# Routed experts computed on gathered rows of their own tokens instead of on all tokens

### Which function is being tuned?

```python
E, TOP_K, H, I, SI = 8, 2, 256, 176, 704
x = hidden_states.reshape(-1, H)                     # 2048 tokens
shared = (silu(x @ sw_gate) * (x @ sw_up)) @ sw_down
probs = softmax(x @ router_w.T)
top_w, top_i = top_k(probs, TOP_K)
top_w = top_w / sum(top_w)
combine = sum(one_hot(top_i, E) * top_w[..., None], axis=1)
h = silu(einsum('th,ehi->eti', x, w_gate)) * einsum('th,ehi->eti', x, w_up)
expert_out = einsum('eti,eih->eth', h, w_down)
routed = einsum('eth,te->th', expert_out, combine)
return routed + sigmoid(x @ shared_gate_w)[:, None] * shared
```

### What was edited?

The dense chunks keep only the shared expert (704 rows: 5 chunks of 128, and a sixth whose 64 gate rows and 64 up rows share one product), so 6 chunks for each of the four groups. For the routed experts, every token gets two places, sorted by expert, in a table of 39 tiles of 128 places (32 tiles' worth of token copies, and at most 7 tiles for the experts' unfilled last ones). GpSimd scatters the rows of the tokens to the places in HBM with 32 indirect transfers. After the 17th chunk's gate and up, a loop over the 39 tiles loads 128 rows, transposes them, splits them, multiplies with the weights of the tile's expert (its number is read into a register), transposes the hidden values, splits them, multiplies with the down weights and stores the tile to HBM. Then 32 indirect transfers bring each token's two rows back, and VectorE adds them to the residual with the routing weights while the remaining chunks of the shared expert run. The weights of all eight experts are loaded and split beforehand. Only the core of the diff is shown.

```diff
 GATES = E + 1
-CH = -(-(E * I + SI) // P)
-LAST = E * I + SI - (CH - 1) * P
+CH = -(-SI // P)
+LAST = SI - (CH - 1) * P
+IH = I // 2
...
-H_RING = 3
-assert (CH - 1) % H_RING != 0
+H_RING = 2
 RING = 4
+TOP_K = 2
+TILES = TOP_K * B * T // P + E - 1
+SPLIT = 15
+X_RING = 4
+O_RING = 4
+G_RING = 4
...
+            for g in range(GROUPS):
+                sp.wait_ge(scattered[g], GTT * TOP_K * 16)
+            sp.wait_ge(hl_done, SPLIT + UP)
+            BEHIND = X_RING + 2
+            for j in range(TILES + BEHIND):
+                if j < TILES:
+                    if j >= X_RING:
+                        sp.wait_ge(xt_mm, j - X_RING + 1)
+                    sp.dma_start(xg[:, j % X_RING, :], slots_x[j * P:(j + 1) * P, :]).then_inc(xg_in[j % X_RING], 16)
+                if j >= BEHIND:
+                    d = j - BEHIND
+                    sp.wait_ge(eo_done, d + 1)
+                    sp.dma_start(slots_o[d * P:(d + 1) * P, :], eo[:, d % O_RING, :]).then_inc(eo_out[d % O_RING], 16)
             for g in range(2 * GROUPS):
...
+            pool.wait_ge(blank_out, 3 * 16)
+            pool.wait_ge(xn_done, 2 * NT)
+            pool.wait_ge(pos_done, TOP_K)
+            for n in range(NT):
+                for k in range(TOP_K):
+                    pool.indirect_dma_start(slots_x[:, :], bass.IndirectOffsetOnAxis(ap=pos[k][:, n:n + 1], axis=0),
+                                            y[:, n, :], None).then_inc(scattered[n // GTT], 16)
+            for i in range(O_RING):
+                pool.wait_ge(eo_out[i], 16 * len(range(i, TILES, O_RING)))
+            for n in range(NT):
+                if n >= G_RING:
+                    pool.wait_ge(mix_done, TOP_K * (n - G_RING + 1))
+                for k in range(TOP_K):
+                    pool.indirect_dma_start(back[:, n % G_RING, k, :], None, slots_o[:, :],
+                                            bass.IndirectOffsetOnAxis(ap=pos[k][:, n:n + 1], axis=0))\
+                        .then_inc(back_in[n % G_RING], 16)
...
+                if SPLIT_AT <= s < SPLIT_AT + E:
+                    e = s - SPLIT_AT
+                    act.wait_ge(expert_in, 32)
+                    act.activation(wegh[:, :, e, :], wegl[:, :, e, :].bitcast(F32), ACT.Copy)
+                    act.activation(wedh[:, :, e, :], wedl[:, :, e, :].bitcast(F32), ACT.Copy).then_inc(weh_done, 1)
...
+            def routed():
+
+                for s in range(-3, TILES):
+                    j = s + 3
+                    if j < TILES:
+                        act.wait_ge(xt_mm, j + 1)
+                        if j >= 2:
+                            act.wait_ge(eg_mm, j - 1)
+                        act.activation(xgh[:, j % 2, :, :], bank[4][:, 0:D], ACT.Copy).then_inc(xgh_done, 1)
+                    j = s + 2
+                    if 0 <= j < TILES:
+                        act.wait_ge(eg_mm, j + 1)
+                        if j >= 2:
+                            act.wait_ge(eh_done, j - 1)
+                        act.activation(eg[:, j % 2, :], bank[5][:, 0:I], ACT.Silu).then_inc(eg_done, 1)
+                    j = s + 1
+                    if 0 <= j < TILES:
+                        act.wait_ge(eht_mm, j + 1)
+                        if j >= 2:
+                            act.wait_ge(eo_mm, j - 1)
+                        act.activation(ehh[:, j % 2, :, :], bank[0][0:IH, 0:2 * P], ACT.Copy).then_inc(ehh_done, 1)
+                    j = s
+                    if 0 <= j < TILES:
+                        act.wait_ge(eo_mm, j + 1)
+                        if j >= O_RING:
+                            act.wait_ge(eo_out[j % O_RING], 16 * (j // O_RING))
+                        act.activation(eo[:, j % O_RING, :], bank[2][:, 0:D], ACT.Copy).then_inc(eo_done, 1)
+
...
+            def route_slots():
+
+                wide_ = lambda a, shape: a.broadcast_to(shape)
+                dve.wait_ge(prefix_mm, 1)
+                dve.wait_ge(tables_in, 64)
...
+                then(dve.scalar_tensor_tensor(slot[:, :, :], wide_(first_e[:, :].unsqueeze(1), [P, NT, E]), float(P),
+                                              inside, ALU.mult, ALU.add))
+                for k in range(TOP_K):
+                    then(dve.tensor_tensor(slot_k[k][:, :, :], slot[:, :, :], rt[1 + k][:, :, :], ALU.mult))
+                    then(dve.tensor_reduce(pos_f[k][:, :], slot_k[k][:, :, :], AX_X, ALU.add))
+                    dve.tensor_copy(pos[k][:, :], pos_f[k][:, :]).then_inc(pos_done, 1)
+                then(dve.tensor_tensor(tiles_e[:, :], tiles_e[:, :], first_e[:, :], ALU.add))
+                then(dve.tensor_tensor(past[:, :, :], wide_(tiles_e[:, :].unsqueeze(1), [P, TILES, E]),
+                                       wide_(number[:, :].unsqueeze(2), [P, TILES, E]), ALU.is_lt))
+                then(dve.tensor_reduce(owner_f[:, :], past[:, :, 0:E - 1], AX_X, ALU.add))
+                dve.tensor_copy(owner[:, :], owner_f[:, :]).then_inc(owner_done, 1)
 
...
+                    b, r = k % 2, rows(k % CH)
+                    dve.wait_ge(silu_done, k + 1)
+                    if k >= 2:
+                        dve.wait_ge(hh_done, k - 1)
+                    if k % CH < CH - 1:
+                        dve.wait_ge(u_done, ups(k) + 1)
+                        up = bank[2 + b][0:r, :]
+                    else:
+                        up = bank[b][r:2 * r, :]
+                    dve.tensor_tensor(hf[0:r, b, :], up, act_g[0:r, b, :], ALU.mult).then_inc(hf_done, 1)
+                    dve.wait_ge(hh_done, k + 1)
+                    h = k % H_RING
                     dve.tensor_tensor(hl_[0:r, h, :], hf[0:r, b, :], hh_[0:r, h, :].bitcast(F32),
                                       ALU.subtract).then_inc(hl_done, 1)
...
+                if SPLIT_AT <= s < SPLIT_AT + E:
+                    e = s - SPLIT_AT
+                    dve.wait_ge(weh_done, e + 1)
+                    for h, l in ((wegh, wegl), (wedh, wedl)):
+                        ins = dve.tensor_tensor(l[:, :, e, :], l[:, :, e, :].bitcast(F32), h[:, :, e, :].bitcast(F32),
+                                                ALU.subtract)
+                    ins.then_inc(wel_done, 1)
+                if s == 0:
+                    route_slots()
+                if s == 2:
+                    route_weights(0)
+                if s == 3:
+                    route_weights(1)
+                if SPLIT <= s < SPLIT + NT // 2:
+                    mix(2 * (s - SPLIT))
+                    mix(2 * (s - SPLIT) + 1)
+                if s >= 0 and s % CH == CH - 1:
+                    add_group(s // CH)
...
+            def mix(n):
+
+                dve.wait_ge(back_in[n % G_RING], 16 * TOP_K * (n // G_RING + 1))
+                if n < CHUNKS // CH * GTT - 2 * GTT:
+                    dve.wait_ge(y3_done, n + 1)
+                for k in range(TOP_K):
+                    dve.scalar_tensor_tensor(y[:, n, :], back[:, n % G_RING, k, :], weight[k][:, n:n + 1], y[:, n, :],
+                                             ALU.mult, ALU.add).then_inc(mix_done, 1)
+                    dve.wait_ge(mix_done, TOP_K * n + k + 1)
 
...
             def add_group(g):
 
                 dve.wait_ge(d_done, g * CH + CH)
-                for j in range(2):
-                    part = y[:, bass.ds(g * GTT + 2 * j, 2), :]
-                    dve.tensor_tensor(part, bank[6 + j][:, :], part, ALU.add).then_inc(y3_done, 1)
...
+                dve.wait_ge(scattered[g], GTT * TOP_K * 16)
+                for j in range(GTT):
+                    n = g * GTT + j
+                    dve.scalar_tensor_tensor(y[:, n, :], bank[6 + j // 2][:, j % 2 * D:(j % 2 + 1) * D],
+                                             shared[:, n:n + 1], y[:, n, :], ALU.mult, ALU.add).then_inc(y3_done, 1)
+                dve.wait_ge(y3_done, g * GTT + GTT)
+
...
+            def routed():
+
+                for s in range(-3, TILES):
+                    j = s + 3
+                    if j < TILES:
+                        dve.wait_ge(xgh_done, j + 1)
+                        dve.tensor_tensor(xgl[:, j % 2, :, :], bank[4][:, 0:D].rearrange("p (c t) -> p c t", c=KC),
+                                          xgh[:, j % 2, :, :].bitcast(F32), ALU.subtract).then_inc(xgl_done, 1)
+                    j = s + 2
+                    if 0 <= j < TILES:
+                        dve.wait_ge(eg_done, j + 1)
+                        if j >= 2:
+                            dve.wait_ge(eht_mm, j - 1)
+                        dve.tensor_tensor(eh[:, j % 2, :], bank[5][:, I:2 * I], eg[:, j % 2, :], ALU.mult)\
+                            .then_inc(eh_done, 1)
+                    j = s + 1
+                    if 0 <= j < TILES:
+                        dve.wait_ge(ehh_done, j + 1)
+                        dve.tensor_tensor(ehl[:, j % 2, :, :], bank[0][0:IH, 0:2 * P].rearrange("p (c t) -> p c t", c=2),
+                                          ehh[:, j % 2, :, :].bitcast(F32), ALU.subtract).then_inc(ehl_done, 1)
```

(162 more changed lines are left out.)

266 lines of the change are left out of this document (134 added, 132 removed).

### What did one profiled run look like?

How to read it: one execution, slowest core, us unless ns; L and a number is a source line. 1 busy time by engine, 2 the same in 40 slices (tenths; PEclk the granted TensorE clock), 3 DMA queues, 4 the chain that set the end, 5 groups by cost and what they waited for, 6 DMA issues and landing times.

```text
span 1195.2 us, 21456 instructions
## 1 busy us (share of the span) xinstructions
PE 1132.2 (95%) x7572; PEld 1004.7 (84%) x7572; DVE 933.5 (78%) x2170; ACT 622.9 (52%) x1573; POOL 321.7 (27%) x257
## 2 busy tenths in 40 slices
PE   5899999999999999999888999998799999999997
PEld 4899999999999999999856888887477777777775
DVE  5999999999999999999887888788566454454554
ACT  4566666656666666666545654464454223232232
POOL 3343333334333243332261332332144000000000
PEclk8999999999999999999988999999899999999999
DMA  9110000000000000000001000000122000000000
GB/s 359 48 28 10 19 19 10 19 10 29 10 17 21 1 28 10 2 1 2 1 23 53 1 2 1 1 1 1 35 80 65 1 1 18 1 1 18 1 10 27
DMA packets 16349, 29.38 MB, mean 25 GB/s; under 512 B 2681, under 2 KB 7801, under 8 KB 15961
## 3 DMA queue, kind: packets, MB, share of 16 engines
q1 hardware_dynamic: 15524, 27.60, 7.0%
q10 hardware_dynamic: 720, 0.42, 0.1%
HBM read 25.91 MB, written 2.10 MB: 23 GB/s over the span
## 4 chain that ended last, share of the span: by engine, by line
PE 75%; DVE 14%; issue 6%; POOL 3%; ACT 1%; DMA 1%; SPq 0%; DVEq 0%; POOLq 0%; ACTq 0%
PE bank L1318 14%; PE bank L1319 14%; PE bank L1320 14%; PE bank L1642 9%; PE bank L1394 4%; PE bank L1346 4%; PE bank L1383 3%; PE bank L1504 3%; DVE rq L1051 2%; POOL qkr L598 2%; PE bank L1395 2%; PE bank L1345 2%; PE bank L1629 2%; DVE xs L1089 2%; PE bank L1481 2%
## 5 line engine op out<-in xcount | busy, mean ns | idle before, releaser
L598 POOL TENSOR_TENSOR qkr<-rcos,rsin 128x512 f32<-128x512 f32 x128 | 165.3, 1292 | 283.2 <-DVE rsin L958 283.2
L724 ACT ACTIVATE qkb<-bank,bqk 128x256 f32<-128x256 f32 x256 | 107.7, 472 | 177.7 <-PE bank L1320 177.7
L1318 PE MATMUL bank<-xh,wqkh 128*128 128x256 f32 x512 | 169.2, 330 | 12.2 <-POOL wqkl L570 12.2
L1320 PE MATMUL bank<-xl,wqkh 128*128 128x256 f32 x512 | 144.9, 283 | 0.0
L1319 PE MATMUL bank<-xh,wqkl 128*128 128x256 f32 x512 | 144.9, 283 | 0.0
L918 ACT ACTIVATE hh_<-hf 128x512 fp32r<-128x512 f32 (+1 forms) x68 | 43.1, 634 | 161.8 <-DVE hf L1246 153.4
L1242 DVE TENSOR_TENSOR gu_t<-bank,act_g 128x512 f32<-128x512 f32 (+1 forms) x68 | 47.0, 691 | 93.4 <-PE bank L1320 75.5
L1318 PEld LDWEIGHTS bank<-xh,wqkh 128*128 128x128 f32 x512 | 98.1, 192 | 15.8 <-issue 9.2
L1318 PE MATMUL bank<-xh,guh 128*128 128x512 f32 x272 | 107.8, 396 | 0.0
L1320 PE MATMUL bank<-xl,guh 128*128 128x512 f32 x272 | 107.1, 394 | 0.0
L1319 PE MATMUL bank<-xh,gul 128*128 128x512 f32 x272 | 106.9, 393 | 0.0
(11 more groups left out here) (222 smaller groups left out, 3368.0 us busy)
## 6 DMA issues: line engine op xcount, KB each, us to landing
guraw<-in_wgu SPq DMA_DIRECT2D x17, 256.0 KB, 2.6
qkraw<-in_wqk SPq DMA_DIRECT2D x16, 256.0 KB, 3.2
xraw<-in_xT SPq DMA_DIRECT2D x4, 512.0 KB, 8.1
vraw<-in_wv SPq DMA_DIRECT2D x8, 256.0 KB, 2.7
oraw<-in_wo SPq DMA_DIRECT2D x8, 256.0 KB, 2.9
y<-in_x SPq DMA_DIRECT2D x1, 2048.0 KB, 13.3
wox<-in_wox SPq DMA_DIRECT2D x1, 2048.0 KB, 19.5
dnraw<-in_wdn SPq DMA_DIRECT2D x16, 128.0 KB, 2.7
```

The costliest lines, as they stand in the source:

```text
L598: pool.tensor_tensor(qkr[:, k % 2, :, :], rcos[:, k % 2, :, :], rsin[:, k % 2, :, :], ALU.add).then_inc(rope_done, 1)
L724: ins = act.activation(qkb[:, k % 2, j, :], bQK[k % 2][:, j * T:(j + 1) * T], ACT.Identity, bias=bqk[:, bass.ds(col, 1)])
L1318: pe.matmul(dst, lh, rh, start=first, stop=False)
L1320: return pe.matmul(dst, lh, rl, start=False, stop=last)
```

### What were the times without the change?

| | |
|---|---|
| time, median of 3 runs | 1204.09 us (1198.96 to 1206.04) |
| time of the profiled execution | 1197.04 us |
| its span in the trace | 1195.2 us |
| TensorE matmul busy | 1132.2 us (95%) |
| VectorE busy | 933.5 us (78%) |
| ScalarE busy | 622.9 us (52%) |
| GpSimd busy | 321.7 us (27%) |
| TensorE's share of the chain that ended last | 75% |
| bytes read from and written to HBM | 25.91 MB, 2.10 MB |

### What was expected?

TensorE, busy all the time at the full clock, was taken to bound the feed-forward layer. The terms 225 - 139 - 10 - 14 - 6 = 56 us less gave 1148 us, with a range of 1105 to 1200 us.

### What happened to the run time?

New time over old: 0.9193, so faster.

The kernel after the change took 1105.82 us (median of 4 runs, 1097.25 to 1110.86), against 1201.53 us for the kernel before on the same chip (median of 4). The ratio is 0.9193, with a 95% interval of 0.9124 to 0.9263. It is faster by some 96 us.

A forecast was written before the change was run, and what follows sets the result against it.

The forecast's parts named there:

- the forecast had 225: Feed-forward layer: 68 dense chunks of about 320 us become 24 of some 95 us, so 225 us are removed.
- The step that failed: Loop over routed tiles: 3.3 us a tile, as single-bank handovers and the register load show; 42 steps make 139 us.
- the first load and the last store: Routed tiles: loading the first and storing the last adds about 6 us to the path.
- The loss at the start: Start of the feed-forward layer: finding the places stalls TensorE, about 10 us.
- the 32 gathers: After the last tile's store: 48 us at a guessed 1.4 us each, about 36 us hidden; 12 to 15 us added.
- The rival named in the forecast: Routed tiles: chained small operations with waits set a 5 us step; 71 us more, 1219 us; slower at 0.10.

### Why the time fell further than forecast

The forecast was 1148 us and the measured time 1105.8 us. The direction and the mechanism were right, one term was much too large, one loss was not foreseen, and the terms for the start and the end came near the measured sizes for other reasons than those given.

**The main cause of the measured gain: TensorE's own work shrank, and up to the end of the loop it still bounds the layer.** Before, 68 dense chunks kept TensorE busy for 324.2 us, from the layer's first product at 862.62 us until VectorE took up the last sum at 1186.83 us. After, 24 chunks are left, 20 at 4.20 us and 4 narrow ones at 2.83 us by the distance of their down products, 95.3 us together. That is 228.9 us removed; the forecast had 225. What replaces it is 39 tiles at a pitch of 2.21 us: the loop takes 97.1 us with its entry and exit, and with the loop left out the layer took 133.4 instead of 231.2 us, 97.8 us less. So 229 us of dense products were given for 97 us of routed ones, and both are paid fully in time.

**The step that failed: a routed tile was put at 3.3 us, 139 us in 42 steps; it takes 2.21 us.** The forecast counted TensorE's part rightly (2.3 us, of which experiments leave about 2.10 us), and ScalarE's as well (1.6 us against 1.46 us). It then added 1 us for the handovers through single banks and for loading the expert's number into a register. The runs show how little that is. With two banks for the rows and for gate and up the pitch was 2.18 us, 0.03 us less. With the down products made twice, 0.69 us more work, the pitch rose by 0.58 us, so about 0.11 us of a tile had been waits that this work covers, and 2.10 us are left. The twelve products make 1.65 us of them by their spacing (six at 0.16 us, six at 0.115 us); the four transposes and the changes between kinds of products fill the rest. No run leaves out the register load alone. The reason stands in the timeline: TensorE works on four tiles in turn, and while ScalarE and VectorE take silu and product of one (0.32 and 0.34 us), TensorE has 1.1 us of transposes and down products of the others (from 991.87 to 993.00 us in one tile). With the 6 us that the forecast added for the first load and the last store, the loop was put at 145 us; that it took 97.1 us (86 us of tiles and 11 us at its two ends, of which TensorE waited 3.8 us for the first load) is 48 us of the miss.

The products' part of the pitch can be had from their columns. The Trainium skill, page "TensorE: Matmul & The Clock Gate", section "Back-to-back issue gap", gives the isolated gap of a product at the full clock as its columns divided by 2.4 GHz and 2.5 ns more, an estimate of 109 ns for 256 columns and 149 ns for 352. The trace agrees within a tenth: 0.11 to 0.12 us and 0.16 us. For streams of 512 columns the same section names 131 ns, which no row here shows: they start 0.23 us apart.

**The loss at the start had the size forecast, by luck.** The forecast said that finding the places would stall TensorE for about 10 us. The stretch ahead of the loop took 76.0 us, and its 15 down and 17 gate and up parts come to 65.8 us at the rates above, so 10.2 us were lost. But finding the places took only 0.8 us of TensorE's time, 17 small products from 880.36 us on, with no wait. TensorE did wait twice, 2.2 and 3.0 us, for VectorE's additions of a finished group (waits of TensorE in this stretch: us in total, times, longest):

```profile
PE bank L1792 <- DVE y L1435: 5.2, 2, 3.0
```

Each time VectorE was splitting an expert's weights (from 907.22 and from 936.22 us, 1.5 us each), and the addition stood behind that. After each wait TensorE ran for some 3 us at the lower clock, with down products 0.21 us apart instead of 0.12 us (the mean granted clock was 0.76 from 908 to 915 us); an estimate from these spacings gives about 3 us for the two together. So the forecast's number held and its reason did not.

**The end was about as long as forecast, for another reason.** The forecast said that the 32 gathers, at a guessed 1.4 us, would need 48 us and outlast the shared chunks by 14 us (32 times 1.4 us is 45 us, so its own figures give 9 us). GpSimd issues one every 1.25 us, so the guess was near, but the gathers do not pace the end: without them and their wait it took 54.3 instead of 58.1 us. Without VectorE's 32 additions too, it took 43.2 us. The end is 20 us longer than its products (29.5 us) and the norm of the last group (8.4 us, as before the change) would need. Of these, 15 us went when gathers and additions were left out, and about 5 us stay unexplained. All additions, the norms of four groups and the hidden values of the last chunks are queued on VectorE there, 41.1 us of work in 58.1 us.

**Not foreseen: the part ahead of the layer became longer.** In seven profiles with the change or edits of it the layer's first product starts at 866.6 to 874.7 us, against 862.6 us in the one profile before. In the profile of the kernel after, this takes 12.0 us back. TensorE's clock was lower where cross-attention opens (0.53 against 0.82 in the same 48 us); what lowers it was not found.

The account in spans is then 228.9 - 97.1 - 30.4 - 12.0 = 89.4 us, which is the difference of the spans (1195.2 and 1105.8 us); the 30.4 us are 10.2 us ahead of the loop and 20.2 us in the end. Against the forecast's 56 us that is 4 us more for the dense products, 48 us more for the loop, 6 us less for the end and 12 us less for the part ahead of the layer, which makes 90 us.

The rival named in the forecast, a chain of small operations that sets a pace of 5 us, did not come about, for the same reason that 3.3 us was too much.

### What carries over to other kernels?

In a loop that is staged over several items, waits are not added to the busiest engine's work: ask for each handover what that engine has to do for other items meanwhile, and charge only what is longer. Here that was about 0.11 us in a tile and not 1 us. Computing routed experts on their own rows paid although it added gathers, scatters and transposes, because the dense form did 229 us of products for what 39 tiles do in 97 us. When an engine stops being the bound of a stretch, look in that stretch for what else is queued on one engine: here the additions on VectorE (11 us of the end), more than the transfers that feed them (4 us), came to pace it.

### What did the runs show of the hardware?

The stretch in which cross-attention opens ran at a lower clock in every profile with the change, though its code computes the same. These rows are that stretch by busy time (PE, PEld, DVE, ACT, POOL, granted clock, DMA share, GB/s), for the kernel before, then after:

```profile
612.00:660.00 48.00, 38.77 (x180) 27.02 (x180) 39.56 (x65) 25.60 (x48) 19.44 (x10) 0.82 0.12 34
```

```profile
612.00:660.00 48.00, 38.70 (x108) 23.01 (x107) 37.51 (x56) 22.67 (x41) 16.98 (x9) 0.53 0.12 39
```

TensorE was equally busy in these 48 us, but got through 108 products instead of 180: at a mean granted clock of 0.53 nearly the whole stretch ran at the lower level of 1.2 GHz, against 0.82 before. In the kernel with two banks it was 0.75 there and the layer started at 866.6 us; where it was 0.51 to 0.55, the layer started at 870.3 to 874.7 us. The clock falls in both kernels between 614 and 617 us. Before the change it was back at 1.00 from 624 to 636 us; in the kernel after it stayed at 0.50 from 616 to 660 us, though TensorE was busy all the time from 624 to 636 us.

TensorE's longest wait in this stretch differs as well, but it comes after the fall. The timeline of TensorE in the kernel after has

```profile
614.74 0.69 PE L470 MATMUL bank<-ident,y 128*128 128x128 f32 x2 [0.83 <-DVE y L453]
...
623.49 0.50 PE L1472 MATMUL bank<-xh,wdqh 128*96 128x256 f32 x1 [3.96 <-DVE xl L460]
```

where the kernel before has

```profile
618.77 0.50 PE L1318 MATMUL bank<-xh,wdqh 128*96 128x256 f32 x1 [1.99 <-DVE xl L401]
```

In the kernel after VectorE was late because two of its norm operations took 2.97 us together, until GpSimd was through with an operation of two inputs (L711); before, the same two took 0.72 us, beside a GpSimd operation of one input (L644):

```profile
617.40 2.77 POOL L709 TENSOR_SCALAR pen<-pen 128x1024 f32<-128x1024 f32 x1
...
619.78 2.97 DVE L453 TENSOR_SCALAR y<-y,ln_mv,ln_rstd 128x256 f32<-128x256 f32 x2
620.26 2.34 POOL L711 TENSOR_TENSOR pen<-pen 128x1024 f32<-128x1024 f32 x1
```

```profile
615.95 2.96 POOL L644 TENSOR_SCALAR pen<-pen 128x1024 f32<-128x1024 f32 x1
...
617.30 0.72 DVE L394 TENSOR_SCALAR y<-y,ln_mv,ln_rstd 128x256 f32<-128x256 f32 x2
```

The Trainium skill, page "SBUF — State Buffer", section "SBUF: two separate sides", says that VectorE and GpSimd share a pair of ports: of an operation of VectorE in a two-port mode, or with two inputs from on-chip memory, and one of GpSimd, the one that starts first holds the pair for its whole length while the other blocks. The 2.97 us fit that if these operations are of that kind, which no row shows; the 0.72 us, which passed beside a running GpSimd operation, do not fit a lock against every such operation, and no run here isolates which ones hold the ports.

The late VectorE and the low clock are two things. Putting back the semaphore increments that the change had removed from this part brought VectorE's 0.72 us back and cut TensorE's longest wait from 3.96 to 1.72 us, but the clock stayed at 0.52 in the same 48 us and the layer started at 870.3 us. The kernel with two banks had the wait of 3.96 us, yet a clock of 0.75 and the layer's start at 866.6 us. So the missing increments go with VectorE's delay, in all eight profiles, and something that was not found keeps the clock low.
